# An even number of edge tiles for each node tile, two of them added in PSUM before one addition; a new order in the first stage

## The chip, the cores and the metric

The kernel runs on one core of a Trainium2 chip, in one launch. The metric is the device time of that core in microseconds (us). The engines are TensorE (PE in the profile, PEld its weight loads), VectorE (DVE), ScalarE (ACT), GpSimd (POOL) and SyncE (SP), which issues most transfers.

## What is computed

A graph network of four layers over 3125 nodes with 256 features, 53125 edges sorted by target node, all in float32. Each layer normalises, takes the positive part and adds its result to x.

```python
h = jnp.maximum(_layernorm(x, axis=-1), 0.0)
x = x + _L0_gnn_ref(h, L0_gnn_weight, src, dst, edge_weight)      # out[src] += w_e * (h @ W)[dst]
h = jnp.maximum(_layernorm(x, axis=-1), 0.0)
x = x + _L1_gnn_ref(h, L1_gnn_weight, src, dst, edge_type_8, edge_weight)  # out[dst] += w_e * (h[src] @ W[type])
h = jnp.maximum(_layernorm(x, axis=-1), 0.0)
x = x + _L2_gnn_ref(h, edge_index, batch0, ...)   # softmax attention over edges of a target, 8 heads, then a transformer's rest
h = jnp.maximum(_layernorm(x, axis=-1), 0.0)
x = x + _L3_gnn_ref(h, L3_gnn_W, L3_gnn_a, src, dst)   # softmax of leaky_relu(s1[src] + s2[dst]) over edges of a target
```

The comments on the right are in my words; a softmax of 8 heads runs over all edges of one target node.

## The kernel before

**Tiles.** Nodes lie in 25 node tiles of 128 (`NT`). Sorted edges lie in 416 blocks of 128 (`EC`). An edge tile is one block as seen by one node tile that has edges in it; a block on the border of two node tiles counts twice, so there are at most 440 edge tiles (`EU = EC + NT - 1`), and attention rounds up to 448 (`ET`). For each tile the kernel keeps the node tile that it belongs to (`own_d`), the local target of each edge (`ldst`), its source and its table row (`src_idx`, `rel_idx`); edges of a block that belong to another node tile get a local target outside 0 to 127 and so vanish in the one-hot matrix.

**Stages.** A list of functions runs in order, each with blocks in which every engine has its own written order, tied to the others by semaphores; a barrier of all engines stands at the end of each block.

- `constants_and_edges` (first stage) loads the five edge arrays, casts them, looks whether they are sorted, counts the edges of each node tile (25 steps on VectorE, L528), works out with small matmuls which block each tile reads (`cols`, `ge_d`, `block_of`, L536 to L560), gathers the blocks (GpSimd, L392), turns them on TensorE into `meta`, and writes the lists that later stages read: `ldst_seq`, `src_seq` and `planes` in DRAM. Layer 0's projection of x (`table`), on TensorE and ScalarE, stands inside the same block: TensorE does the projection ahead of the first small matmul (L471), for which L536 on VectorE waits. The block also loads X, takes its moments, and writes zeros to `partial` (four copies of the nodes).
- `add_by_source` (layer 0) goes through 440 tiles in groups of four (`G0`), ten groups to a loop pass. TensorE makes each tile's messages, ScalarE copies them from PSUM, VectorE makes the indices (`idx`, L945), and GpSimd adds them by indirect DMA into `partial` (L1005). Five groups of buffers (`R0`) go round.
- `sum_relations` (layer 1) goes through 440 tiles in groups of five (`G`). GpSimd gathers 128 rows of `rel_table` (L1058), TensorE multiplies them by a one-hot matrix that carries the weights (L1071), and VectorE adds the product of each tile to `acc` at its node tile (L1084).
- `attend` runs twice, tag `t2` for layer 2 and `t3` for layer 3, over 112 groups of four tiles, eight groups to a loop pass. For a group GpSimd gathers rows (L1204); TensorE brings the targets' values to the edges (`pE`, L1216); VectorE makes scores (L1411 and L1414, or L1417); every four groups a softmax over 16 tiles is done; VectorE weights the rows (L1427); TensorE sums them with a one-hot matrix (L1243); VectorE adds each tile's product to `acc` (L1377). VectorE's order within one step is written out in `work`: additions for the group weighted in the step before, scores of a new group, weighting of the next.

Between them stand projections, normalising, layer 2's output projection (tag `dO`) and its feed-forward part.

Of the kernel before, what the change touches and what calls it, by code (L numbers as in the profile page):

```python
# [33 lines left out]
G = 5  # L34
NG = 4
ITER = EU // (G * NG)
LONG = 16
ET = -(-EU // (2 * LONG)) * 2 * LONG
GA = 4
NA = 2 * LONG // GA  # L40
BODY = ET // (2 * LONG)
# [10 lines left out]
NG0 = 10  # L52
T0 = G0 * NG0
ITER0 = EU // T0
R0 = 5
ROWS = NTP * NP
SPARE = NT * NP
assert EU == ITER * G * NG and EU == ITER0 * T0 and NT == NF + 1 and LONG * H == P
# [18 lines left out]
def build(nc, x, src, dst, edge_type_8, edge_weight, L0_gnn_weight, L1_gnn_weight, L2_gnn_Wq, L2_gnn_Wk,  # L77
# [8 lines left out]
    edges = dram("edges", [EC, P * 4])  # L86
# [9 lines left out]
    with top:  # L96
# [31 lines left out]
        meta = sb(top, "meta", [P, ET, 4])  # L128
# [145 lines left out]
        def constants_and_edges():  # L274

            with ExitStack() as c:
# [19 lines left out]
                p_out = (p_own_s, p_own_d)  # L296
# [8 lines left out]
                seqt = sb(c, "seqt", [ET // 4, 3, 4, P])  # L305
                plane = sb(c, "plane", [ET // 4, 4, PLANE])
                s_planes, s_line, s_flat = (sem(c, "e_" + n) for n in ("planes", "line", "flat"))
                w0 = sb(c, "w0", [P, 2, D])
                stats = sb(c, "stats0", [NP, NTP, 6])
                h = sb(c, "h0", [NP, 2, D])  # L310
                hT = sb(c, "hT0", [P, 2, 2, NP])
                s_w0, s_st, s_sq, s_mom, s_acc, s_zero = (
                    sem(c, "e_" + n) for n in "w0 st sq mom acc zero".split())
                h_made, turned, hT_made, made, taken = ([sem(c, f"e_{n}{s}") for s in range(2)]
                                                        for n in "h_made turned hT_made made taken".split())
# [5 lines left out]

                with nc.Block() as block:
# [22 lines left out]
                    @block.sync  # L345
                    def _(sp):
                        last = (P - 1) * EC
# [5 lines left out]
                        sp.dma_start(nextn[0:P - 1, :], dst[1:last + 1].rearrange("(p e) -> p e", e=EC)).then_inc(s_in, 16)  # L353
                        sp.dma_start(nextn[P - 1:P, 0:E - last - 1], dst[last + 1:E].rearrange("(p e) -> p e", p=1)).then_inc(s_in, 16)
# [8 lines left out]
                    def _(dve):  # L363
# [5 lines left out]
                        go(v.memset(typn[:, :], 0))  # L369
                        go(v.memset(one[:, :], 1.0))  # L370
                        v.memset(wgt[:, :], 0.0).then_inc(s_load, 1)
                        dve.wait_ge(s_load, 1)
                        dve.wait_ge(s_in, 16 * 10)
# [11 lines left out]
                with nc.Block() as block:  # L385
                    @block.gpsimd
                    def _(pool):
                        g = nc.gpsimd
                        pool.wait_ge(s_off, 1)
                        pool.wait_ge(s_rows, 16)  # L390
# [5 lines left out]
                    @block.scalar  # L396
                    def _(act):
                        for s in range(2):
                            act.sem_inc(hT_made[s], 1)
                            act.sem_inc(taken[s], 1)  # L400
                        act.wait_ge(s_sq, 1)
                        nc.scalar.activation(rstd[:, :], rstd[:, :], ACT.Sqrt).then_inc(s_sq, 1)
                        act.wait_ge(s_mom, 1)

                        with act.Fori(0, NTP // 2) as it:
                            for s in range(2):
                                at = bass.ds(it * 2 + s, 1)
                                act.wait_ge(turned[s], it + 1)
                                nc.scalar.activation(h[:, s, :], X[:, at, :].rearrange("p t f -> p (t f)"), ACT.Relu,
                                                     bias=nmr[:, at], scale=rstd[:, at]).then_inc(h_made[s], 1)  # L410
                            for s in range(2):
                                act.wait_ge(turned[s], it + 2)
                                act.wait_ge(made[s], it + 1)
                                nc.scalar.activation(hT[:, s, :, :], p_meta[s][:, 0:2, 0:NP], ACT.Copy).then_inc(hT_made[s], 1)
                            for s in range(2):
                                act.wait_ge(made[s], it + 2)
                                nc.scalar.activation(table[:, bass.ds(it * 2 + s, 1), :].rearrange("p t f -> p (t f)"),
                                                     p_out[s][0:NP, 0:D], ACT.Copy).then_inc(taken[s], 1)

                    @block.sync  # L420
                    def _(sp):
                        sp.wait_ge(s_set, 1)
                        sp.wait_ge(s_acc, 1)
                        sp.dma_start(w0[:, :, :], L0_gnn_weight.rearrange("(k p) n -> p k n", p=P)).then_inc(s_w0, 16)
                        sp.dma_start(X[:, 0:NF, :], x[0:NF * NP, :].rearrange("(t p) f -> p t f", p=NP)).then_inc(s_x, 16)
                        sp.dma_start(X[0:LAST, NF, :], x[NF * NP:N, :]).then_inc(s_x, 16)
                        sp.wait_ge(s_fill, 1)
                        sp.dma_start(edges.rearrange("b (e f) -> (b e f)", f=4).rearrange("(p w) -> p w", p=P),
# [4 lines left out]
                        for k, seq in ((1, ldst_seq), (2, src_seq)):  # L433
                            sp.wait_ge(s_trc, k + 1)
                            for i in range(4):
                                sp.dma_start(seq[i * q * P:(i + 1) * q * P].rearrange("(p e) -> p e", e=P),
                                             seqt[:, k, i, :]).then_inc(s_seq, 16)
                        sp.wait_ge(s_planes, 1)
                        for i in range(4):
                            sp.dma_start(planes[i * q:(i + 1) * q, :], plane[:, i, :]).then_inc(s_seq, 16)  # L440
                        sp.wait_ge(s_x, 32)
                        sp.wait_ge(s_seq, 16 * 12)
                        sp.wait_ge(s_zero, 16 * G0)

                    @block.tensor
                    def _(pe):
                        mm = nc.tensor.matmul
                        for s in range(2):
                            pe.sem_inc(turned[s], 1)
                            pe.sem_inc(made[s], 1)  # L450
                        pe.wait_ge(s_w0, 16)
                        with pe.Fori(0, NTP // 2) as it:
                            for s in range(2):
                                pe.wait_ge(h_made[s], it + 1)
                                pe.wait_ge(hT_made[s], it + 1)
                                for k in range(2):
                                    ins = nc.tensor.transpose(p_meta[s][:, k, 0:NP], h[:, s, k * P:(k + 1) * P], ident[0:NP, 0:NP])
                                ins.then_inc(turned[s], 1)
# [576 lines left out]
        def sum_relations():  # L1035

            with ExitStack() as c:
# [8 lines left out]
                def product(q, i):  # L1046
                    return pM[q % 2][0:NP, i * D:(i + 1) * D]
# [602 lines left out]
```

## Time and profile before

| what | value |
|---|---|
| three timed runs | 4063.88, 4065.1, 4066.83 us (median 4065.1) |
| profiled execution | 4064.15 us, span 4062.4 us |
| mean granted TensorE clock | 0.724 of full |
| busy, share of the span | PE 62%, PEld 44%, DVE 57%, ACT 25%, POOL 52% |
| DMA | 475.10 MB, mean 117 GB/s |

Times in the profile are of one execution. A busy time says how long an engine had work in hand; the idle time ahead of an instruction is shown in brackets with what ended it. SPq is SyncE's issuing of a transfer. A fast granted clock of 1 is 2.4 GHz, 0.5 is 1.2 GHz, and a share between the two is a mixture of them.

### The profile page before, as it was taken

To read this page: it belongs to the slowest core of one execution; us is meant where nothing else is said; L and a number is where in the kernel's file an instruction comes from. 1 tells how busy PE (TensorE), PEld (TensorE's weight loads), DVE (VectorE), ACT (ScalarE), POOL (GpSimd) and SP (SyncE) were. 2 spreads that over 40 slices of the span, in tenths; PEclk is the share of its full clock that TensorE was granted. 3 is DMA by queue.
4 is the path that set the end of the run, shared out by engine and by line. 5 is a ranking of instruction groups with operands and counts; after the bars stand their busy time and mean duration, and the time that the engine had idled before them with its cause. 6 is when DMAs were issued, how large, how long until landed. Compare 5 with 4: busy or idle time off the path is not lost. (4 is left out here: it accounts for less than half of the span.)

```text
span 4062.4 us, 49442 instructions
## 1 busy us (share of the span) xinstructions
PE 2531.2 (62%) x8612; PEld 1804.2 (44%) x8613; DVE 2313.0 (57%) x5258; ACT 1020.6 (25%) x2645; POOL 2096.3 (52%) x1798
## 2 busy tenths in 40 slices
PE   1466666666095666647666666666573677777774
PEld 0344444444043444434444444444363465555553
DVE  2454444444334555553777777777635366666665
ACT  1232222222030000002222222222363332333231
POOL 0188888888206777742444444443000465565651
PEclk9776666666596776678888888888786765666666
DMA  2477777776653333324555555554000444444442
GB/s 98 137 107 102 102 102 103 102 101 86 152 242 118 105 105 105 104 73 156 170 159 161 162 161 162 160 163 127 21 0 8 135 124 114 121 119 119 117 116 59
DMA packets 258740, 475.10 MB, mean 117 GB/s; under 512 B 47708, under 2 KB 151430, under 8 KB 255366
## 3 DMA queue, kind: packets, MB, share of 16 engines
q0 software_dynamic: 142144, 298.04, 34.1%
q1 hardware_dynamic: 116550, 176.60, 13.3%
q14 instruction: 35, 0.29, 0.0%
q8 instruction: 11, 0.18, 0.0%
HBM read 360.15 MB, written 114.31 MB: 117 GB/s over the span
## 5 line engine op out<-in xcount | busy, mean ns | idle before, releaser
L1005 POOL DMA_INDIRECT partial<-msg,idx x440 | 712.9, 1620 | 178.1 <-DMA partial<-msg,idx 79.6
L1204 POOL DMA_INDIRECT t3rows<-wh_table,t3idx x448 | 490.1, 1094 | 556.1 <-DVE t3idx L1430 244.7
L1204 POOL DMA_INDIRECT t2rows<-kv_table,t2idx x448 | 451.2, 1007 | 570.0 <-PE t2pM L1243 264.5
L1058 POOL DMA_INDIRECT g1msg<-rel_table,g1idx x440 | 417.7, 949 | 322.0 <-DVE g1idx L1095 188.3
L1071 PE MATMUL g1pM<-g1msg,g1oh 128*128 128x256 f32 x880 | 338.8, 558 | 227.9 <-DMA g1msg<-rel_table,g1idx 166.0
L1243 PE MATMUL t3pM<-t3rows,t3oh 128*128 128x264 f32 x896 | 393.2, 613 | 118.1 <-DVE t3rows L1427 118.1
L968 PE MATMUL pE<-table,join 128*128 x880 | 380.4, 601 | 100.2 <-ACT join L981 97.2
L1243 PE MATMUL t2pM<-t2rows,t2oh 128*128 128x264 f32 x896 | 321.7, 519 | 166.0 <-DVE t2rows L1427 166.0
L1071 PEld LDWEIGHTS g1pM<-g1msg,g1oh 128*128 128x128 f32 x880 | 239.2, 282 | 327.9 <-DVE acc L1084 256.8
L1243 PEld LDWEIGHTS t3pM<-t3rows,t3oh 128*128 128x128 f32 x896 | 260.1, 304 | 199.2 <-issue 122.9
L1084 DVE TENSOR_TENSOR acc<-acc,g1pM 128x256 f32 x440 | 185.1, 421 | 247.6 <-PE g1pM L1071 188.9
L1377 DVE TENSOR_TENSOR acc<-acc,t3pM 128x264 f32 x448 | 192.3, 429 | 231.8 <-PE t3pM L1243 201.5
L1243 PEld LDWEIGHTS t2pM<-t2rows,t2oh 128*128 128x128 f32 x896 | 212.8, 254 | 240.8 <-issue 175.4
L968 PEld LDWEIGHTS pE<-table,join 128*128 128x128 f32 x880 | 216.5, 288 | 222.9 <-issue 203.6
L1377 DVE TENSOR_TENSOR acc<-acc,t2pM 128x264 f32 x448 | 192.3, 429 | 193.3 <-PE t2pM L1243 149.8
L961 PE MATMUL pJ<-same,ohw 128*128 128x128 f32 x880 | 173.5, 358 | 175.3 <-DVE ohw L934 174.3
L1216 PE MATMUL t2pE<-table,t2oht 128*128 x896 | 254.6, 434 | 25.0 <-DVE t2oht L1317 15.8
L961 PEld LDWEIGHTS pJ<-same,ohw 128*128 128x128 f32 x880 | 147.2, 253 | 242.2 <-DVE ohw L934 238.0
L945 DVE TENSOR_TENSOR idx<-where,spare 128x4 int32<-128x4 f32 x110 | 18.0, 164 | 415.9 <-DMA partial<-msg,idx 415.7
L987 ACT ACTIVATE msg<-pE 128x256 f32<-128x256 f32 x440 | 168.6, 383 | 291.6 <-PE pE L968 284.2
L1216 PEld LDWEIGHTS t2pE<-table,t2oht 128*128 128x128 f32 x896 | 196.1, 225 | 86.4 <-issue 51.2
L1216 PEld LDWEIGHTS t3pE<-table,t3oht 128*128 128x128 f32 x896 | 176.4, 275 | 36.9 <-issue 20.5
(334 smaller groups left out, 3940.6 us busy)
## 6 DMA issues: line engine op xcount, KB each, us to landing
t2bl<-ldst_seq SPq DMA_DIRECT2D x112, 256.0 KB, 5.4
t3bl<-ldst_seq SPq DMA_DIRECT2D x112, 256.0 KB, 4.0
bs<-src_seq SPq DMA_DIRECT2D x110, 256.0 KB, 3.9
rel_table<-ry SPq DMA_DIRECT2D x26, 1024.0 KB, 3.8
partial<-acc SPq DMA_DIRECT2D x4, 3328.0 KB
part<-partial SPq DMA_DIRECT2D x4, 3200.0 KB, 22.7
t2rows<-kv_table,t2idx POOLq DMA_INDIRECT x448, 3.7
t3rows<-wh_table,t3idx POOLq DMA_INDIRECT x448, 2.8
```

Of the source, the lines that this page charges most:

```text
L945: v.tensor_tensor(idx[:, q % R0, :], where[:, :], spare[:, :], ALU.add).then_inc(idx_made, 1)
L961: ins = nc.tensor.matmul(pJ[q % 2][:, i * P:(i + 1) * P], ohw[:, q % 2, i, :], same[:, q % 2, i, :], start=True, stop=True)
L968: nc.tensor.matmul(pE[n % 2][:, 0:D], join[:, q % 2, i * P:(i + 1) * P], table[:, bass.ds(own[i], 1), :], start=True, stop=True).then_inc( ...
L987: nc.scalar.activation(msg[:, q % R0, i, :], pE[n % 2][:, 0:D], ACT.Copy).then_inc(messaged, 1)
L1005: nc.gpsimd.indirect_dma_start(partial, bass.IndirectOffsetOnAxis(ap=idx[:, q % R0, i:i + 1], axis=0), msg[:, q % R0, i, :], None, compute ...
L1058: nc.gpsimd.indirect_dma_start(msg[:, q, i, :], None, rel_table, bass.IndirectOffsetOnAxis(ap=idx[:, q, i:i + 1], axis=0)).then_inc(filled ...
L1071: nc.tensor.matmul(product(q, i), oh[:, q * G + i, :], msg[:, q, i, :], start=True, stop=True).then_inc(summed, 1)
L1084: v.tensor_tensor(at, at, product(q, i).unsqueeze(1), ALU.add).then_inc(added, 1)
L1204: nc.gpsimd.indirect_dma_start(rows[:, k, i, :], None, table_of, bass.IndirectOffsetOnAxis(ap=idx[:, k, i:i + 1], axis=0)).then_inc(gather ...
L1216: ins = nc.tensor.matmul(pE[k % 2][:, i * front:(i + 1) * front], oht[:, k % 2, i * P:(i + 1) * P], table[:, bass.ds(own[i], 1), 0:front], ...
L1243: nc.tensor.matmul(product(g, i), oh[:, g % 4, i, :], rows[:, g, i, front:wide], start=True, stop=True).then_inc(summed, 1)
L1377: v.tensor_tensor(a, a, product(k - LAG, i).unsqueeze(1), ALU.add).then_inc(added, 1)
```

## The change

1. Every node tile gets an even number of edge tiles. The count per node tile is rounded up to even on VectorE (three more operations on `cols`); a surplus tile reads a blank block, the new last row of `edges`. There are 464 tiles (`ET`), in layers 0 and 1 too, where 440 were.
2. In layer 1 and in both attention layers the matmuls of two tiles, which now always belong to one node tile, accumulate into one bank of PSUM, and VectorE adds the sum once. Layer 1 goes in groups of four, not five; attention in 116 groups, not 112, with four groups behind the last loop pass; which bank a pair takes and which addition frees it is written out.
3. Layer 0 goes through 464 tiles with four groups to a loop pass and four groups of buffers.
4. In the first stage, each edge array is loaded in three parts (112 rows, 15 rows and the last), the targets first, the shifted targets (`nextn`) on ScalarE's queue; X and layer 0's weight are loaded in the first block; the moments of X come behind `block_of`; the stores of `ldst_seq`, `src_seq` and `planes` are issued by ScalarE; the weights of the edges get a tile of their own (`weight`), so that `meta` need not stay; and the projection of layer 0 leaves the block: `begin`, the new first stage, calls `constants_and_edges` and then the common `project`, and waits for the zeros of `partial` at its end.

```diff
-G = 5
+G = 4
-ET = -(-EU // (2 * LONG)) * 2 * LONG
+ET = -(-((EU + NT) // 2 * 2) // LONG) * LONG
+ITER = ET // (G * NG)
+GROUPS = ET // GA
+BODY = GROUPS // NA
-NG0 = 10
+NG0 = 4
-ITER0 = EU // T0
-R0 = 5
+ITER0 = ET // T0
+R0 = 4
...
+                even = 112
-                        for a, to in ((src, srcn), (dst, dstn), (edge_type_8, typn), (edge_weight, wgt)):
-                            sp.dma_start(to[0:P - 1, :], a[0:last].rearrange("(p e) -> p e", e=EC)).then_inc(s_in, 16)
+                        for a, to in ((dst, dstn), (src, srcn), (edge_type_8, typn), (edge_weight, wgt)):
+                            sp.dma_start(to[0:even, :], a[0:even * EC].rearrange("(p e) -> p e", e=EC)).then_inc(s_in, 16)
+                            sp.dma_start(to[even:P - 1, :], a[even * EC:last].rearrange("(p e) -> p e", e=EC)).then_inc(s_in, 16)
...
+                        sp.wait_ge(s_set, 1)
+                        sp.dma_start(w0[:, :, :], L0_gnn_weight.rearrange("(k p) n -> p k n", p=P)).then_inc(s_w0, 16)
+                        sp.dma_start(X[:, 0:NF, :], x[0:NF * NP, :].rearrange("(t p) f -> p t f", p=NP)).then_inc(s_x, 16)
+                        sp.dma_start(X[0:LAST, NF, :], x[NF * NP:N, :]).then_inc(s_x, 16)
+
+                    @block.scalar
+                    def _(act):
+                        act.wait_ge(s_load, 1)
+                        act.dma_start(nextn[0:even, :], dst[1:even * EC + 1].rearrange("(p e) -> p e", e=EC)).then_inc(s_in, 16)
...
+                        for k, seq in ((1, ldst_seq), (2, src_seq)):
+                            act.wait_ge(s_trc, k + 1)
+                            for i in range(4):
+                                act.dma_start(seq[i * q * P:(i + 1) * q * P].rearrange("(p e) -> p e", e=P),
+                                             seqt[:, k, i, :]).then_inc(s_seq, 16)
+                        act.wait_ge(s_planes, 1)
+                        for i in range(4):
+                            act.dma_start(planes[i * q:(i + 1) * q, :], plane[:, i, :]).then_inc(s_seq, 16)
...
-                        moments_on_vector(dve, X, stats, s_st, s_sq, go)
-                        dve.sem_inc(s_mom, 1)
...
+                        go(v.tensor_scalar(cols[:, 3:4], cols[:, 3:4], 0.5, 0.25, ALU.mult, ALU.add))
+                        go(v.tensor_scalar(cols[:, 3:4], cols[:, 3:4], MAGIC, -MAGIC, ALU.add, ALU.add))
+                        go(v.tensor_scalar(cols[:, 3:4], cols[:, 3:4], 2.0, None, ALU.mult))
...
+                        dve.wait_ge(s_x, 32)
+                        moments_on_vector(dve, X, stats, s_st, s_sq, go)
                         go(v.tensor_copy(own_d[:, :], p_own_d[0:1, 0:ET]))
...
+        def begin():
...
+                constants_and_edges(w0, s_w0, s_zero)
...
+                project("d0", whole(w0), D, 1, put, copies=1)
...
-                                pe.wait_ge(added, it * T + (q + 1) * G)
+                                pe.wait_ge(added, it * (T // 2) + (q + 1) * (G // 2))
                                 for i in range(G):
-                                    nc.tensor.matmul(product(q, i), oh[:, q * G + i, :], msg[:, q, i, :],
-                                                     start=True, stop=True).then_inc(summed, 1)
+                                    nc.tensor.matmul(product(q, i // 2), oh[:, q * G + i, :], msg[:, q, i, :],
+                                                     start=i % 2 == 0, stop=i % 2 == 1).then_inc(summed, 1)
...
-                            for i in range(G):
-                                dve.wait_ge(added, it * T + (q * G + i + 2 * G))
-                                at = acc[:, bass.ds(node_tile[i], 1), 0:D]
-                                v.tensor_tensor(at, at, product(q, i).unsqueeze(1), ALU.add).then_inc(added, 1)
+                            for pair in range(G // 2):
+                                dve.wait_ge(added, it * (T // 2) + (q * (G // 2) + pair + G))
+                                at = acc[:, bass.ds(node_tile[2 * pair], 1), 0:D]
+                                v.tensor_tensor(at, at, product(q, pair).unsqueeze(1), ALU.add).then_inc(added, 1)
...
+                def bank(k, pair):
+
+                    n = (k % NA) * 2 + pair
+                    return 1 if n == 2 * NA - 1 else n % 3
+
+                def free_after(k, pair):
+
+                    n = (k % NA) * 2 + pair
+                    return {1: 1, 2: 1, 2 * NA - 1: 1}.get(n, 2)
...
                                 for i in range(GA):
-                                    n = (k - LAG) * GA + i
-                                    need(pe, added, NA * GA, it, n - (1 if g == 0 and i < 2 else 2))
-                                    nc.tensor.matmul(product(g, i), oh[:, g % 4, i, :], rows[:, g, i, front:wide],
-                                                     start=True, stop=True).then_inc(summed, 1)
+                                    if i % 2 == 0:
+                                        need(pe, added, NA * 2, it, (k - LAG) * 2 + i // 2 - free_after(g, i // 2))
+                                    nc.tensor.matmul(product(g, i // 2), oh[:, g % 4, i, :], rows[:, g, i, front:wide],
+                                                     start=i % 2 == 0, stop=i % 2 == 1).then_inc(summed, 1)
...
-                                for i in range(GA):
-                                    n = (k - LAG) * GA + i
-                                    dve.wait_ge(summed, it * (NA * GA) + (n + 1))
-                                    need(dve, added, NA * GA, it, n)
-                                    a = acc[:, bass.ds(own[i], 1), :]
-                                    v.tensor_tensor(a, a, product(k - LAG, i).unsqueeze(1), ALU.add).then_inc(added, 1)
+                                for pair in range(2):
+                                    n = (k - LAG) * 2 + pair
+                                    dve.wait_ge(summed, it * (NA * GA) + (2 * n + 2))
+                                    need(dve, added, NA * 2, it, n)
+                                    a = acc[:, bass.ds(own[2 * pair], 1), :]
+                                    v.tensor_tensor(a, a, product(k - LAG, pair).unsqueeze(1), ALU.add).then_inc(added, 1)
```

## Rows read from the trace of the kernel before

**Rows 1.** Busy time by stretch: from:to, length, PE, PEld, DVE, ACT, POOL, PEclk, DMA.
```profile
0.00:184.15 184.15, 52.49 (x208) 32.77 (x209) 59.95 (x161) 35.61 (x80) 12.67 (x20) 0.89 0.34 115
184.15:1051.50 867.35, 553.68 (x1760) 363.76 (x1760) 376.17 (x770) 234.27 (x550) 712.94 (x440) 0.66 0.71 100
...
1893.00:2880.00 987.00, 624.18 (x2128) 449.47 (x2128) 756.97 (x1469) 264.13 (x757) 451.24 (x448) 0.83 0.54 156
...
3184.70:4036.00 851.30, 605.59 (x2128) 486.14 (x2128) 525.20 (x1385) 264.03 (x757) 490.15 (x448) 0.60 0.42 114
```

**Rows 2.** Line L1005, layer 0's scatters, and who waited for them (us, times).
```profile
L1005 POOL DMA_INDIRECT partial<-msg,idx x440: 1542/1542/2052, 195.7 to 1041.0; - x147
...
  DVE idx L945: 415.7, 103
```

**Rows 3.** Line L1058, layer 1's gathers, and two of their waits (us, times).
```profile
L1058 POOL DMA_INDIRECT g1msg<-rel_table,g1idx x440: 942/946/1050, 1230.8 to 1781.3; - x147
...
  PE g1pM L1071: 9.4, 31
  DVE g1idx L1085: 7.0, 23
```

**Rows 4.** Timeline of VectorE, end of layer 1: start, length, instruction, wait ahead.
```profile
1789.12 2.67 DVE L1084 TENSOR_TENSOR acc<-acc,g1pM 128x256 f32 x5 [4.15 <-PE g1pM L1071]
```

**Rows 5.** Line L1427, the weightings: ns min/median/max, first and last start.
```profile
L1427 DVE TENSOR_TENSOR t2rows<-t2rows,t2pcols x112: 1239/1249/1259, 1935.8 to 2874.2; 128x1056 f32<-128x1056 f32 x112
L1427 DVE TENSOR_TENSOR t3rows<-t3rows,t3pcols x112: 1237/1251/1301, 3220.2 to 4029.1; 128x1056 f32<-128x1056 f32 x112
```

**Rows 6.** Timelines of TensorE and VectorE in layer 2: two steps, last adds.
```profile
2304.97 3.88 PE L1243 MATMUL t2pM<-t2rows,t2oh 128*128 128x264 f32 x8 [0.80 <-DVE t2rows L1427]
...
2308.99 0.43 DVE L1377 TENSOR_TENSOR acc<-acc,t2pM 128x264 f32 x1 [0.45 <-PE t2pM L1243]
...
2322.14 2.05 PE L1243 MATMUL t2pM<-t2rows,t2oh 128*128 128x264 f32 x8 [2.67 <-DVE t2rows L1427]
...
2324.92 0.43 DVE L1377 TENSOR_TENSOR acc<-acc,t2pM 128x264 f32 x1 [0.21 <-DVE acc L1377]
```

**Rows 7.** Timelines of the same engines in layer 3: one step.
```profile
3609.99 3.04 PE L1243 MATMUL t3pM<-t3rows,t3oh 128*128 128x264 f32 x8 [1.31 <-DVE t3rows L1427]
...
3613.17 0.43 DVE L1377 TENSOR_TENSOR acc<-acc,t3pM 128x264 f32 x1 [0.45 <-PE t3pM L1243]
```

**Rows 8.** Waits of the whole trace: us in total, times, longest us.
```profile
DVE acc L1377 <- PE t3pM L1243: 201.5, 373, 1.4
```

**Rows 9.** The page's groups: busy, mean ns of one, idle time ahead.
```profile
L1243 PE MATMUL t3pM<-t3rows,t3oh 128*128 128x264 f32 x896 | 393.2, 613 | 118.1 <-DVE t3rows L1427 118.1
...
L1243 PE MATMUL t2pM<-t2rows,t2oh 128*128 128x264 f32 x896 | 321.7, 519 | 166.0 <-DVE t2rows L1427 166.0
```

**Rows 10.** Timelines of SyncE's queue and VectorE in the first stage.
```profile
7.32 8.38 SPq L351 DMA_DIRECT2D dstn<-in_dst  x1
...
49.56 0.38 DVE L374 CAST srcf<-srcn 128x416 f32<-128x416 int32 x1 [45.38 <-DMA nextn<-in_dst]
...
56.26 0.48 DVE L510 MEMSET X<- 128x512 f32 x1 [3.32 <-PEq L117]
...
70.82 8.72 DVE L145 BATCH_NORM_STATS2 stats<-X 128x6 f32<-128x256 f32 x26 [14.07 <-DMA X<-in_x]
...
81.91 0.38 DVE L517 TENSOR_SCALAR bind<-dstf 128x416 f32<-128x416 f32 x1
...
139.17 0.15 DVE L536 COPY cols<-p_col 25x1 f32<-25x1 f32 x1 [26.38 <-PE p_col L471]
...
155.09 1.77 DVE L565 COPY meta<-p_meta 128x448 f32<-128x448 f32 x2 [7.58 <-PE p_meta L488]
...
177.94 1.77 SPq L440 DMA_DIRECT2D planes<-plane  x4
```

**Rows 11.** Line L720, passes of layer 2's output projection: first and last start.
```profile
L720 PE MATMUL dOpO<-wo,dOhT x104: 379/379/789, 2896.4 to 2933.3; 128*128 128x256 f32 x104
```

More of the change, by code:

```diff
@@ L127, in build @@
         own_d = sb(top, "own_d", [1, ET], I32)
-        meta = sb(top, "meta", [P, ET, 4])
+        weight = sb(top, "weight", [P, ET])
         rel_idx = sb(top, "rel_idx", [P, ET + 2 * LONG], I32)
@@ L305, in constants_and_edges @@
                 seqt = sb(c, "seqt", [ET // 4, 3, 4, P])
+                blank_block = sb(c, "blank_block", [1, P, 4])
+                meta = sb(c, "meta", [P, ET, 4])
                 plane = sb(c, "plane", [ET // 4, 4, PLANE])
                 s_planes, s_line, s_flat = (sem(c, "e_" + n) for n in ("planes", "line", "flat"))
-                w0 = sb(c, "w0", [P, 2, D])
                 stats = sb(c, "stats0", [NP, NTP, 6])
[L310 to L315, printed above, removed]
+                s_st, s_sq = (sem(c, "e_" + n) for n in "st sq".split())
                 srcn, dstn, typn, nextn = (sb(c, n, [P, EC], I32) for n in ("srcn", "dstn", "typn", "nextn"))
@@ L320, in constants_and_edges @@
                             "set in const ch pe cnt end rows seq x blk off ready tr trc fill m mc".split())
+                even = 112
+                last = (P - 1) * EC
                 with nc.Block() as block:
@@ L447, in _ @@
                         mm = nc.tensor.matmul
[L448 to L458, printed above, removed]
-                            for s in range(2):
-                                pe.wait_ge(hT_made[s], it + 2)
-                                pe.wait_ge(taken[s], it + 1)
-                                for k in range(2):
-                                    ins = mm(p_out[s][0:NP, 0:D], hT[:, s, k, :], w0[:, k, :], start=k == 0, stop=k == 1)
-                                ins.then_inc(made[s], 1)
-                        for s in range(2):
-                            pe.wait_ge(taken[s], NTP // 2 + 1)
-                            pe.wait_ge(hT_made[s], NTP // 2 + 1)
                         pe.wait_ge(s_cnt, 1)
@@ L569, in _ @@
                         go(v.tensor_copy(rel_idx[:, 0:ET], meta[:, :, 0]))
+                        go(v.tensor_copy(weight[:, :], meta[:, :, 2]))
                         go(v.memset(rel_idx[:, ET:ET + 2 * LONG], 0))
@@ L765, in _, with put @@
                                 sp.wait_ge(s_d[s], stores * 16 * (NTP // 2) + 1)
+        def begin():
+            with ExitStack() as c:
+                w0 = sb(c, "w0", [P, 2, D])
+                s_w0, s_zero = sem(c, "w0_in"), sem(c, "zero_in")
+                constants_and_edges(w0, s_w0, s_zero)
+                with nc.Block() as block:
+                    @block.tensor
+                    def _(pe):
+                        pe.wait_ge(s_w0, 16)
+                def put(who, eng, it, s, pO, made, taken, stored):
+                    if who == "act":
+                        eng.wait_ge(made[s], it + 2)
+                        nc.scalar.activation(table[:, bass.ds(it * 2 + s, 1), :].rearrange("p t f -> p (t f)"),
+                                             pO[s][0:NP, 0:D], ACT.Copy).then_inc(taken[s], 1)
+                project("d0", whole(w0), D, 1, put, copies=1)
+                with nc.Block() as block:
+                    @block.sync
+                    def _(sp):
+                        sp.wait_ge(s_zero, 16 * G0)
         def whole(wt):
@@ L1040, in sum_relations @@
                 idx = sb(c, "g1idx", [P, NG, G], I32)
-                pM = [ps(c, f"g1pM{i}", [P, 3 * 512]) for i in range(2)]
+                pM = [ps(c, f"g1pM{i}", [P, 2 * 512]) for i in range(2)]
                 filled = [sem(c, f"g1filled{q}") for q in range(NG)]
@@ L1173, in steps @@
                             work(it, k - 1)
-                    for k in range(LAG + 1):
-                        work(BODY, k - 1)
+                    for k in range(GROUPS % NA + LAG + 1):
+                        work(BODY + k // NA, k % NA - 1)
                 with nc.Block() as block:
@@ L1617, in _ @@
                         sp.wait_ge(s_o, 16 * (len(cuts) + 1))
-        stages = [constants_and_edges,
+        stages = [begin,
                   add_by_source,
```

86 lines of the change are left out of this document (25 added, 61 removed).

## The prediction

> **What bounds the kernel now.** I read the busy times by stage first, to see which engine fills each stage; then the lines of that engine, for the price of one tile; then the steps in which two engines alternate, for what ends last. The profiled execution took 4064.15 us, 4062.4 of it span and 1.75 around it; the median of the three runs is 4065.1, so the sum below, made against 4064.15, stands 1 us under it.
>
> In layer 0 (`add_by_source`) GpSimd is busy 712.94 of 867.35 us, VectorE only 376.17 [rows 1]. The scatters begin at 195.7 and the last at 1041.0, so 845.3/439 = 1.925 us a tile, and VectorE waits 415.7 us for them to land [rows 2]: it is far ahead, and GpSimd with its transfers sets the time. Layer 1 (`sum_relations`) has the same picture: gathers from 1230.8 to 1781.3, 550.5/439 = 1.254 a tile, with little waiting for other engines [rows 3].
>
> In the two attention layers no engine is full; VectorE, 756.97 of 987 us in layer 2, is nearest [rows 1]. The weighting (L1427), one for each group of four tiles, shows the pace: 112 from 1935.8 to 2874.2 are 938.4/111 = 8.454 a group in layer 2, and 808.9/111 = 7.287 in layer 3 [rows 5]. One step is a chain: the weighting on VectorE, eight passes of TensorE (two a tile), the last of four adds (L1377), and only behind it VectorE's dots and the next weighting. In the step at 2304.97 TensorE ends at 2308.85 and the last add starts 0.14 later, having waited for TensorE; in the step at 2322.14 TensorE is quicker, ends at 2324.19, and the last add starts at 2324.92, 0.73 later, queued behind its three fellows [rows 6]. The first three adds thus lie inside TensorE's time, wholly in slow steps and all but 0.6 us in quick ones.
>
> The first stage, 184.15 us [rows 1], is a chain on VectorE with four holes: the edge loads (the first cast waits 45.38 and starts at 49.56), the load of X (14.07), layer 0's projection (26.38 ahead of L536) and the gather of blocks (7.58 ahead of L565) [rows 10].
>
> **The change part by part.**
>
> *24 more tiles in layer 0:* 24 × 1.925 = **+46.2**. A blank tile issues its scatter like any other. Four groups of buffers in place of five let VectorE run one group (7.7 us) less ahead; its work is 376.17/110 = 3.4 us a group [rows 1], less than half of GpSimd's 7.7, so the idle 415.7 us hide the loss and I price it at nothing. Without that cover each of 116 groups would pay VectorE's 3.4 us too, 397 us, a bound that the waiting excludes.
>
> *24 more in layer 1:* 24 × 1.254 = +30.1. Behind the last gather, which starts at 1781.3 [rows 3], there remain one group's matmuls and adds, the last five from 1789.12 to 1791.79 [rows 4], some 9.5 us after the gather is issued. One tile of five less is −1.9 and half the adds −0.5 more at the very end: −2.4. **+27.7.** The other adds saved are worth nothing, as GpSimd seldom waits for either engine: 9.4 us for TensorE and 7.0 for VectorE's indices [rows 3]. If those 16.4 went too, 11.3 would be left; without the shorter end it is 30.1.
>
> *Layer 2: 116 groups, two adds in each.* Four groups more are 4 × 8.454 = +33.8. What is saved is only how late the last add comes: it can start 0.14 behind TensorE, so 0 in a slow step and 0.73 − 0.14 = 0.59 in a quick one. A round of four groups has about two of each, 1.3 us in all, and 29 rounds give −37.7. **−3.9** together. Bounds: nothing saved, +33.8; all of the adds' time saved, rival B. That two matmuls which add into one bank of PSUM cost more than two into different ones is not shown for this line; the projections do it for the two halves of a weight at 379 ns a pass [rows 11], quicker than the 519 here [rows 9] though 256 columns stand beside 264, so I take no difference.
>
> *Layer 3.* TensorE's granted clock is 0.60 of full against 0.83 in layer 2 [rows 1], a pass takes 613 ns against 519 [rows 9], and the adds keep within it: the step at 3609.99 ends at 3613.03 and the last add starts at 3613.17, 0.14 later [rows 7]. Of 448 adds 373 wait for TensorE [rows 8]; for the few late ones I take a tenth of layer 2's saving, 3.8. So 4 × 7.287 = 29.1, less 3.8: **+25.3**, bounds 29.1 and, at layer 2's saving, −8.6.
>
> *First stage.* A load of 127 rows takes SP 8.38 us to issue, some 66 ns a row, and four such stand ahead of the last. Cut into 112 + 15 + 1, with `nextn` on ScalarE's queue, I take them to go like the stores of 112 rows, four of which are issued in 1.77 [rows 10]; the first cast then starts near 12, **−37.5** (−35 to −39.5). X is loaded in the same block: its wait goes, **−14.1**. The moments with their memset (70.82 to 81.91, 11.1 us) move behind L560, where VectorE waits 7.58 for the gather anyway: **−7.6**. The projection leaves the chain: 26.38 less one matmul's answer, **−26.0**. It comes back behind the stage as `project("d0")`, which I price by layer 2's output projection: its passes run from 2896.4 to 2933.3 [rows 11], with the first transposes ahead and the last additions behind some 39.5 us, and I add one for the normalising and 3.3 for one more boundary, what stands ahead of the first memset of the block that follows the flag [rows 10]: **+43.8**. Three operations on `cols`, a copy of the weights and 464 columns for 448: **+1.9**. The stores of `seqt` and `plane` have 116 rows: if four engines share a store, 29 × 66 ns × 4 = 7.7 us against 1.77, **+5** (rounded down) on the last. Sum: **−34.5** (−26 to −42, but for rival E).
>
> By the Trainium skill ("DMA: Bandwidth & Descriptors", section "Why a DMA increments its semaphore by 16 and not by 1") a transfer spreads over the largest number of engines, up to 16, that divides its rows: one for 127, 16 for 112, four for 116. The trace agrees on the 127-row loads, at 66 ns a row in series. The rule speaks for the loads' new cut and against the stores of 116 rows, and by it the stores would cost those 5 us.
>
> **Sum.** −34.5 + 46.2 + 27.7 − 3.9 + 25.3 = +60.8, and 4064.15 + 60.8 = **4125**.
>
> **The rivals.**
>
> B, *the adds' own time counts.* 216 adds fewer at 0.429 us are −92.7 in each attention layer: layer 2 33.8 − 92.7 = −58.9, layer 3 −63.6, and the whole −34.5 + 46.2 + 27.7 − 58.9 − 63.6 = −83.1: **3981**, faster. For it: VectorE is the fullest engine. Against: the last add starts 0.14 behind TensorE in slow steps. It decides from 0.26 us a step beyond what I take, as 232 steps × 0.26 = 60.
>
> C, *TensorE's clock rises in layer 3.* Were passes there to take layer 2's 519 ns, not 613, eight would save 0.75 and 116 groups 87: **4038**. For it: TensorE no longer waits for an add before it fills a bank again. Against: the steps keep their length, so TensorE's pauses do too.
>
> D, *layer 2 saves nothing*, as TensorE slows in the quick steps: 37.7 more, **4163**.
>
> E, *the first stage gives nothing*: stores of 116 rows go one row at a time, 4 × 116 × 66 ns = 30.6 us for the planes in place of 1.77, and the eight stores ahead of them in the same queue, of a third of the bytes, push them back by some 8: about 32 beyond the +5, so −2.5 is left: **4157**.
>
> **How the numbers follow.** A, the sum, has 0.66 (its own range 4098 to 4150: the first stage's bounds and some 18 either way in the attention layers), B 0.11, C 0.07, D 0.09, E 0.07. B and C, 0.18, are left out of the range; D and E lie inside: 4085 to 4172. A measurement of this kernel can tell about 0.2%, 8 us, from no change. Faster: B and C, 0.18; within 8 us, mixtures of C with D or E, 0.05; slower 0.77.
>
> **What would show it.** The first scatter near 161 in place of 195.7, and 464 of them 1.925 apart; gathers of layer 1 still 1.254 apart; weightings 8.1 apart in layer 2 and 7.25 in layer 3, with the last add 0.14 behind TensorE in every step; the first cast near 12, the wait ahead of L536 gone, and some 44 us of projection before the first load of layer 0 near 150. I am wrong if weightings come closer than 7.9 and 7.0, if a granted clock moves by over 0.05, or if the stores of `plane` take over 15 us.

## The result and the profile after

The changed kernel takes 4135.8 us (median of 4 runs, 4127.52 to 4142.61) against 4064.49 before: ratio 1.0179, with a 95% interval of 1.015 to 1.0208. It is slower by 71 us, where the sum said 61. The profiled execution, span 4127.5, is at the lower end of its runs; it is 65.1 us longer than the profiled one of before (4062.4), and these 65.1 are what the stages below divide among them.

Busy times by stretch of the kernel after, columns as in [rows 1]; the cuts lie at the first load of layer 0, its last scatter, and the ends of the two attention layers:

```profile
0.00:153.45 153.45, 50.34 (x208) 33.28 (x209) 73.09 (x193) 25.63 (x54) 13.98 (x20) 1.00 0.43 138
153.45:1065.00 911.55, 578.15 (x1856) 381.98 (x1856) 396.36 (x812) 247.60 (x580) 751.15 (x464) 0.67 0.71 101
...
1937.60:2910.00 972.40, 603.52 (x2204) 458.98 (x2204) 683.46 (x1289) 273.35 (x784) 493.94 (x464) 0.84 0.57 164
3213.00:4101.00 888.00, 634.50 (x2204) 510.01 (x2204) 442.38 (x1202) 273.30 (x784) 511.39 (x464) 0.59 0.43 114
```

The scatters, the gathers of layer 1 and the weightings after; they answer to [rows 2, 3, 5]:

```profile
L993 POOL DMA_INDIRECT partial<-msg,idx x464: 1546/1550/2118, 165.0 to 1055.7; - x155
...
L1046 POOL DMA_INDIRECT g1msg<-rel_table,g1idx x464: 942/947/1064, 1240.5 to 1821.7; - x155
...
L1425 DVE TENSOR_TENSOR t2rows<-t2rows,t2pcols x116: 1240/1248/1259, 1980.5 to 2905.0; 128x1056 f32<-128x1056 f32 x116
L1425 DVE TENSOR_TENSOR t3rows<-t3rows,t3pcols x116: 1237/1252/1259, 3249.9 to 4095.8; 128x1056 f32<-128x1056 f32 x116
```

From first and last starts, the 65 us divide so (predicted, then measured):

| part | predicted | measured | from |
|---|---|---|---|
| up to the first scatter | −34.5 | −30.7 | 165.0 against 195.7 |
| layer 0's scatters | +46.2 | +45.4 | 890.7 against 845.3 |
| last scatter to layer 1's first gather | 0 | −5.0 | 184.8 against 189.8 |
| layer 1's gathers | +30.1 | +30.7 | 581.2 against 550.5 |
| last gather to last addition's end | −2.4 | +4.5 | 15.0 against 10.5 |
| layer 2, first to last weighting | −3.9 | −13.9 | 924.5 against 938.4 |
| layer 3, first to last weighting | +25.3 | +37.0 | 845.9 against 808.9 |
| the rest | 0 | −2.9 | 65.1 less the rows above |

A tile still costs 890.7/463 = 1.924 in layer 0 and 581.2/463 = 1.255 in layer 1. A group of four takes 924.5/115 = 8.039 in layer 2 and 845.9/115 = 7.356 in layer 3.

The first stage after, on VectorE and the two issuing queues, for [rows 10]:

```profile
9.98 0.58 DVE L384 CAST srcf<-srcn 128x416 f32<-128x416 int32 x1 [4.27 <-DMA wgt<-in_edge_weight]
...
21.80 0.38 DVE L477 TENSOR_SCALAR bind<-bind 128x416 f32<-128x416 f32 x1 [4.10 <-issue]
...
52.78 0.15 DVE L495 COPY cols<-p_col 25x1 f32<-25x1 f32 x1 [0.55 <-PE p_col L436]
...
76.08 1.82 DVE L530 COPY meta<-p_meta 128x464 f32<-128x464 f32 x2 [3.19 <-PE p_meta L453]
...
99.82 2.50 ACTq L417 DMA_DIRECT2D planes<-plane  x4
...
103.17 0.62 DVE L581 TENSOR_TENSOR closed<-starts,p_own_s 1x464 f32<-1x464 f32 x1
111.92 1.09 ACT L643 ACTIVATE d0h<-X,nmr,rstd 128x256 f32<-128x256 f32 x2 [40.94 <-PEq L662]
```

The first cast starts at 10, not 49.6, and L495 no longer waits for a projection. Three holes are left in the chain: 4.10 us ahead of L477, which nothing in the profile ends; 3.19 behind the gather of blocks, though the moments fill 11 us ahead of it; and 8.13 from VectorE's end at 103.79 to the projection's first operation, of which the sum had 5 for the stores. The first load of layer 0 is issued at 153.45.

One quick step of layer 2 and one of layer 3 after, TensorE's eight passes and the two additions, for [rows 6, 7]:

```profile
2316.17 2.04 PE L1241 MATMUL t2pM<-t2rows,t2oh 128*128 128x264 f32 x8 [1.78 <-DVE t2rows L1425]
...
2317.57 0.43 DVE L1375 TENSOR_TENSOR acc<-acc,t2pM 128x264 f32 x1 [1.14 <-PE t2pM L1241]
2318.45 0.43 DVE L1375 TENSOR_TENSOR acc<-acc,t2pM 128x264 f32 x1 [0.45 <-PE t2pM L1241]
...
3610.41 3.75 PE L1241 MATMUL t3pM<-t3rows,t3oh 128*128 128x264 f32 x8 [1.66 <-DVE t3rows L1425]
...
3612.57 0.43 DVE L1375 TENSOR_TENSOR acc<-acc,t3pM 128x264 f32 x1 [1.49 <-PE t3pM L1241]
3614.39 0.43 DVE L1375 TENSOR_TENSOR acc<-acc,t3pM 128x264 f32 x1 [1.39 <-PE t3pM L1241]
```

In both steps the last addition waits for TensorE and starts 0.23 to 0.24 behind its end (2318.45 − 2318.21; 3614.39 − 3614.16). Over all 116 groups of a layer the mean is 0.226 in layer 2 and 0.225 in layer 3, from 0.145 to 0.266. Before, that was 0.73 in quick steps and 0.14 in slow ones. In each layer 230 of the 232 additions wait for TensorE:

```profile
DVE acc L1375 <- PE t3pM L1241: 343.0, 230, 2.7
DVE acc L1375 <- PE t2pM L1241: 250.2, 230, 2.3
```

### The profile page after: what moved, and what is told of

The parts are those of the page before. It is cut to its first block and busy times, and to the rows that moved or that the text cites. A ratio compares the mean times of both kernels' runs of the same rounds, so it can differ in the third digit from the quotient of the medians.

```text
span 4127.5 us, 49305 instructions
## 1 busy us (share of the span) xinstructions
PE 2556.8 (62%) x8908; PEld 1845.8 (45%) x8909; DVE 2110.7 (51%) x4813; ACT 1042.6 (25%) x2703; POOL 2223.2 (54%) x1878
## 5 line engine op out<-in xcount | busy, mean ns | idle before, releaser
L993 POOL DMA_INDIRECT partial<-msg,idx x464 | 751.1, 1619 | 238.8 <-ACT msg L975 112.4
L1202 POOL DMA_INDIRECT t3rows<-wh_table,t3idx x464 | 511.4, 1102 | 571.6 <-DVE t3idx L1428 244.7
L1202 POOL DMA_INDIRECT t2rows<-kv_table,t2idx x464 | 493.9, 1065 | 517.7 <-PE t2pM L1241 218.4
L1046 POOL DMA_INDIRECT g1msg<-rel_table,g1idx x464 | 441.1, 951 | 324.4 <-DVE g1idx L1083 183.3
L1241 PE MATMUL t3pM<-t3rows,t3oh 128*128 128x264 f32 x928 | 409.9, 616 | 122.9 <-DVE t3rows L1425 122.9
L956 PE MATMUL pE<-table,join 128*128 x928 | 393.3, 590 | 108.6 <-ACT join L969 105.0
L949 PE MATMUL pJ<-same,ohw 128*128 128x128 f32 x928 | 185.1, 361 | 193.4 <-DVE ohw L922 193.0
L1072 DVE TENSOR_TENSOR acc<-acc,g1pM 128x256 f32 x232 | 97.7, 421 | 363.5 <-PE g1pM L1059 346.0
L1375 DVE TENSOR_TENSOR acc<-acc,t3pM 128x264 f32 x232 | 99.5, 429 | 346.5 <-PE t3pM L1241 343.0
L1375 DVE TENSOR_TENSOR acc<-acc,t2pM 128x264 f32 x232 | 99.5, 429 | 252.7 <-PE t2pM L1241 250.2
L1214 PEld LDWEIGHTS t3pE<-table,t3oht 128*128 128x128 f32 x928 | 187.3, 281 | 37.5 <-issue 19.0
```

Of the source, the lines that this page charges most:

```text
L949: ins = nc.tensor.matmul(pJ[q % 2][:, i * P:(i + 1) * P], ohw[:, q % 2, i, :], same[:, q % 2, i, :], start=True, stop=True)
L956: nc.tensor.matmul(pE[n % 2][:, 0:D], join[:, q % 2, i * P:(i + 1) * P], table[:, bass.ds(own[i], 1), :], start=True, stop=True).then_inc( ...
L993: nc.gpsimd.indirect_dma_start(partial, bass.IndirectOffsetOnAxis(ap=idx[:, q % R0, i:i + 1], axis=0), msg[:, q % R0, i, :], None, compute ...
L1046: nc.gpsimd.indirect_dma_start(msg[:, q, i, :], None, rel_table, bass.IndirectOffsetOnAxis(ap=idx[:, q, i:i + 1], axis=0)).then_inc(filled ...
L1072: v.tensor_tensor(at, at, product(q, pair).unsqueeze(1), ALU.add).then_inc(added, 1)
L1202: nc.gpsimd.indirect_dma_start(rows[:, k, i, :], None, table_of, bass.IndirectOffsetOnAxis(ap=idx[:, k, i:i + 1], axis=0)).then_inc(gather ...
```

## The experiments

Below, "the first scatter" and the like are read from each run's trace as in the table above.

**The first stage alone.** The changed first stage, but the tiles, matmuls and additions of before:

```diff
-G = 4
+G = 5
-ET = -(-((EU + NT) // 2 * 2) // LONG) * LONG
+ET = -(-EU // (2 * LONG)) * 2 * LONG
...
-                                                     start=i % 2 == 0, stop=i % 2 == 1).then_inc(summed, 1)
+                                                     start=True, stop=True).then_inc(summed, 1)
```

> The first stage as changed; tiles (440 and 448) and one addition a tile as before. Theory of the sum: the first scatter comes some 31 us earlier than before and every later stage takes what it took before, so 4064.5 - 31 = about 4033; stores of 112 rows may give one or two more. Rival, the first stage gives nothing because its work only moves: 4064. Second rival, the move disturbs later stages (bigger gap ahead of layer 1, another clock): the stage is 31 shorter but the total is less than 20 shorter.

Measured: 4024.81 us, ratio 0.9906 (0.989 to 0.9923). The first scatter comes at 155.6, 40.1 earlier than before and 9.4 earlier than in the changed kernel; the later stages are within 3 us of before. So the first stage gives more than the sum said, and 464 tiles take part of it back. The last operation of the edge stage and the first of the projection here:

```profile
99.07 0.60 DVE L577 TENSOR_TENSOR closed<-starts,p_own_s 1x448 f32<-1x448 f32 x1
102.40 1.09 ACT L639 ACTIVATE d0h<-X,nmr,rstd 128x256 f32<-128x256 f32 x2 [31.98 <-PEq L658]
```

2.73 us lie between them, not 8.13. Rows of a quarter of the tiles are 112 here, 116 there.

**Stores of 116 rows cut in two.**

```diff
-                            act.dma_start(planes[i * q:(i + 1) * q, :], plane[:, i, :]).then_inc(s_seq, 16)
+                            for a, b in ((0, even), (even, q)):
+                                act.dma_start(planes[i * q + a:i * q + b, :], plane[a:b, i, :]).then_inc(s_seq, 16)
```

The stores of `ldst_seq` and `src_seq` are cut alike.

> The changed kernel, with each store of 116 rows cut into 112 and 4 rows. Theory that 116 rows go over fewer engines: from VectorE's last operation of the edge stage to the first of the projection 8.1 us fall to about 3 (2.7 with 112 rows alone), the first scatter comes 5 earlier, the total is 5 less. Rival, the end of the stage is late for the block boundary alone: nothing changes, or twelve more issues make it 4 longer.

```profile
103.19 0.62 DVE L583 TENSOR_TENSOR closed<-starts,p_own_s 1x464 f32<-1x464 f32 x1
106.50 1.09 ACT L645 ACTIVATE d0h<-X,nmr,rstd 128x256 f32<-128x256 f32 x2 [35.87 <-PEq L664]
```

2.69 us in place of 8.13, although twice as many stores are issued; the first scatter comes at 159.7, 5.3 earlier. The median is 4132.55 us (4125.71 to 4144.32), too wide to show 5 us by itself. The price of stores of 116 rows is shown: 5.4 us. By a rule of the Trainium skill ("DMA: Bandwidth & Descriptors", section "Why a DMA increments its semaphore by 16 and not by 1") 116 rows go over four engines. The 5 us that the prediction worked out on that footing agree in size with these 5.4; no view here shows the engines themselves. Of the other 4 us of the 9.4, 3.2 lie in the gather of blocks: its first matmul starts 14.3 behind `block_of` in the changed kernel (74.93 − 60.67) and 11.1 with 112 rows (71.22 − 60.11). What that gather costs is taken up below.

**Layer 0's projection back in the edge stage**, the moments ahead of the counting:

```diff
+                        dve.wait_ge(s_x, 32)
+                        moments_on_vector(dve, X, stats, s_st, s_sq, go)
+                        dve.sem_inc(s_mom, 1)
                         n0 = go.n
...
-                project("d0", whole(w0), D, 1, put, copies=1)
```

> The changed kernel with layer 0's projection put back into the edge stage, ahead of the first small matmul, and the moments ahead of the counting; X is loaded early as in the changed kernel. Theory of the chain: the projection runs under the counting from about 36 to 92, the first small matmul waits for it until 92 instead of 53, then the same chain follows without the 47 us behind it: first loads of layer 0 near 147 in place of 153, 6 us less. Rival, the move out of the stage was worth what the sum's two terms say apart from the early loads (-26 in the chain, +44 behind it, so a loss of 18): 18 us less. Second rival, it was a gain: the stage gets longer.

Measured: the first scatter at 161.2, 3.8 earlier; 4132.85 us. The same edit on the kernel with the first stage alone:

> The first stage as changed with the tiles and additions of before, and layer 0's projection back inside the edge stage. Theory that the projection's move itself cost some 4 us: the first scatter comes near 151 in place of 155.6, the total is 4 less than the run with the first stage alone, about 4021. Rival, with 112-row stores nothing waits behind the stage and the move is worth nothing: 155.6 and 4025.

The first scatter comes at 151.8 (155.6), the total is 4020.59 us, ratio 0.9886 (0.987 to 0.9903): the lowest median here of a version that serves any graph. So taking the projection out of the chain won nothing: its 26 us of waiting came back as a stage of its own, and the gain of the first stage is all in the loads of the edges and of X.

These two runs also show what the gather of blocks costs. The stretch from `block_of` to the first matmul on the gathered blocks, columns as in [rows 1], in four kernels: before, the first stage alone, the changed kernel with the projection inside, and the changed kernel:

```profile
146.17:153.96 7.79, 0.00 (x0) 0.00 (x1) 1.31 (x3) 0.00 (x0) 3.91 (x4) 0.50 0.42 118
60.11:71.22 11.11, 0.00 (x1) 0.01 (x1) 10.54 (x36) 0.23 (x1) 3.91 (x4) 1.00 0.95 309
100.23:111.37 11.14, 0.00 (x0) 0.00 (x0) 1.34 (x3) 0.00 (x0) 5.20 (x4) 0.50 0.29 86
60.67:74.93 14.26, 0.00 (x1) 0.00 (x1) 11.62 (x37) 0.23 (x1) 5.21 (x4) 1.00 0.80 228
```

The first two gather 112 rows, the last two 116. In the first and third the zeros of `partial` have been written by then; in the second and fourth they still fill the DMA engines (the last two columns are the DMA engines' busy share and GB/s). So 116 rows cost 3.2 to 3.4 us. Another 3.1 to 3.3 come when the gather stands so early that it meets the zeros; the moments of X run beside it in the same two kernels, and the two were not tried apart. VectorE is busy until 72.89 in the changed kernel, so that one of these delays alone is hidden, as in the first stage alone (the copy of `meta` follows at 72.35 without a wait); only both together leave the hole of 3.19.

**464 tiles without pairs.** One matmul group and one addition a tile, everything else as changed (the last lines of the first diff, and the additions of before).

> 464 tiles and the new first stage, but one matmul group and one addition a tile in layers 1 to 3. Theory that the additions lie inside TensorE's time: layer 2 goes back to 8.45 a group (+48 beside the changed kernel), layer 3 to about 7.29 (-8), layer 1 within 3: about 4176. Rival, the additions' own time counts: 232 x 0.429 more in each attention layer, +199, 4335. Second rival, adding two matmuls in PSUM slows layer 3 much: layer 3 falls by 20 or more here and the total is below 4150.

```profile
L1415 DVE TENSOR_TENSOR t2rows<-t2rows,t2pcols x116: 1237/1249/1259, 1980.0 to 2952.6; 128x1056 f32<-128x1056 f32 x116
L1415 DVE TENSOR_TENSOR t3rows<-t3rows,t3pcols x116: 1237/1253/1294, 3298.0 to 4134.7; 128x1056 f32<-128x1056 f32 x116
```

Measured: 4167.41 us, where 4176 was expected and 4335 by the rival. Layer 2 takes 972.6/115 = 8.457 a group, just the price of before; layer 3 836.7/115 = 7.276. At equal tiles the pairs are thus worth −48 in layer 2, +9 in layer 3, and nothing in layer 1's gathers (580.8 against 581.2): some 39 us in the profiled executions, 32 by the medians. The 464 tiles cost 143 beside the first stage alone (4167.41 − 4024.81), about 8 of them ahead of the first scatter.

**The second matmul overwrites the first** (half of the messages of layers 1 to 3 are left out):

```diff
-                                                     start=i % 2 == 0, stop=i % 2 == 1).then_inc(summed, 1)
+                                                     start=True, stop=True).then_inc(summed, 1)
```

> The changed kernel, but the second matmul of each pair overwrites the first (each tile starts its sum anew), so half of the messages of layers 1 to 3 are left out. Theory that in layer 3 the last addition starts later behind TensorE (0.23 us, not 0.15) because VectorE now waits a whole pair, not because of the sum in PSUM: 0.23 stays, step lengths stay within 0.03 (8.04 and 7.34), total within 8 of the changed kernel. Rival, summing in PSUM costs: the gap goes back to 0.15 and layer 3 to 7.28, 7 to 10 us less.

Measured: 4138.99 us (2 runs); layer 3 takes 845.7 us, and its last addition still starts 0.23 behind TensorE (mean over 116 groups). A pass of layer 3 takes 617 ns in the mean, 616 in the changed kernel. Summing in PSUM thus costs nothing that can be seen. The later start goes with waiting for the pair; why such a wait ends later was not tried. In layer 2 TensorE's eight passes took 2.84 in the mean, 2.72 in the changed kernel, and the layer 938.5 us.

**Layer 3 alone without pairs.**

```diff
+                pairs = tag != "t3"
+                each = 2 if pairs else GA
...
-                                for pair in range(2):
+                                for j in range(each):
```

> The changed kernel with one matmul group and one addition a tile in layer 3 alone; layers 1 and 2 keep their pairs. Theory that pairs cost layer 3 some 0.07 us a group: 7.28 a group, 6 to 9 us less than the changed kernel. Rival, the difference between 7.29 and 7.36 was a matter of the granted clock of one run: the layer's time stays within 4.

Measured: 4125.39 us. Layer 3 takes 836.0 us, 7.270 a group; the five runs of 464 tiles with pairs, the overwriting one among them, lie at 842.4 to 846.5. The loss by pairs in layer 3, 6 to 10 us, is shown for 464 tiles; for 448 see the last run.

**Blank tiles spread over rows.** These edges need 446 tiles, so 18 of the 464 stand at the end. Only tiles past the last block read the blank block (L523 takes the smaller of the counted block and the last row of `edges`), and its 128 gathered rows were one and the same, row 0. A surplus tile further up reads no blank block, contrary to the list of changes, but the next block of edges, all of which lie outside its node tile and vanish.

```diff
+                        go(v.tensor_copy(blank_block[:, :, 0], iota_f[0:1, :]))
+                        go(v.tensor_copy(blank_block[:, :, 3], iota_f[0:1, :]))
```

> The changed kernel, with the blank block's table rows and sources spread over rows 0 to 127, where all 128 were row 0. With these edges 446 tiles are needed, so 18 blank tiles stand at the end of the lists. Theory that gathers of one row land late: the time from layer 1's last gather to its last addition falls from 15 to about 10 us, total 5 us less, all else equal. Rival, groups of four end late by their order: 15 us stay, total unchanged.

Layer 1's last matmuls of the changed kernel, then of this one (the last gathers are issued at 1821.70 and 1822.32):

```profile
1818.76 3.52 PE L1059 MATMUL g1pM<-g1msg,g1oh 128*128 128x256 f32 x8 [3.21 <-DMA g1msg<-rel_table,g1idx]
1825.65 3.49 PE L1059 MATMUL g1pM<-g1msg,g1oh 128*128 128x256 f32 x8 [3.37 <-DMA g1msg<-rel_table,g1idx]
1831.96 3.64 PE L1059 MATMUL g1pM<-g1msg,g1oh 128*128 128x256 f32 x8 [2.82 <-DMA g1msg<-rel_table,g1idx]
```

```profile
1820.31 1.99 PE L1061 MATMUL g1pM<-g1msg,g1oh 128*128 128x256 f32 x8 [1.59 <-DMA g1msg<-rel_table,g1idx]
1825.24 3.67 PE L1061 MATMUL g1pM<-g1msg,g1oh 128*128 128x256 f32 x8 [2.95 <-DMA g1msg<-rel_table,g1idx]
```

A group's matmuls start 3.0 behind its last gather's issue in the steady state of both. In the last five groups of the changed kernel that grows to 3.8, 5.5, 7.1, 9.0 and 10.3; with rows spread it stays at 3.0. From last gather to last addition's end 7.7 us pass in place of 15.0. The median is 4124.43 us.

**448 tiles**, enough for these edges, not for every graph:

```diff
-ET = -(-((EU + NT) // 2 * 2) // LONG) * LONG
+ET = 448
```

> The changed kernel with 448 tiles in place of 464: enough for these edges (446), not for every graph. Theory that tiles have a fixed price: 16 x 1.924 + 16 x 1.255 + 4 x 8.04 + 4 x 7.36 = 112 us less than the changed kernel, about 4023, below the kernel before. Beside the run with the first stage alone it shows what pairing is worth at about equal tiles: layer 2 shorter by 111 x 0.41 = 46, layer 3 longer by 8. Rival, the price of blank tiles is largely hidden: less than 60 us are saved, 4075 or more.

```profile
L1425 DVE TENSOR_TENSOR t2rows<-t2rows,t2pcols x112: 1237/1248/1259, 1914.2 to 2822.6; 128x1056 f32<-128x1056 f32 x112
L1425 DVE TENSOR_TENSOR t3rows<-t3rows,t3pcols x112: 1237/1253/1260, 3167.4 to 3963.5; 128x1056 f32<-128x1056 f32 x112
```

Measured: 3998.04 us, ratio 0.9841 (0.9825 to 0.9858), 138 less than the changed kernel where 112 were expected; 10 more come from 112-row stores and gathers, 6 from the blank tail. The attention layers missed their prices both ways: layer 2 gave 16 us and not 32 (8.184 a group), layer 3 gave 50 and not 29 (7.173 a group, with a granted clock of 0.65 in that stretch, not 0.60). The second half of the expectation missed too. Beside the first stage alone, which has the same 448 tiles there, layer 2 is shorter by 27 and not 46 (908.4 against 935.8), and layer 3 is shorter by 15 where a loss of 8 was expected (796.1 against 811.1). To see what set the clock of layer 3:

> 448 tiles, pairs in layers 1 and 2, one addition a tile in layer 3. With 448 tiles and pairs layer 3 took 7.17 a group at a granted clock of 0.65, with 464 and pairs 7.33 to 7.36 at 0.60. Theory that the pairs cost layer 3 0.07 a group at equal clock: if the clock falls back to 0.60 the layer takes 7.28 a group and the total is 10 more than the paired run, about 4008. Rival, the number of tiles set the clock: 0.65 stays, the layer goes below 7.15 a group, and the total is 5 to 8 less, about 3992.

Measured: 3995.59 us (3992.42 to 4007.28); layer 3 7.262 a group at 0.62. The pace is nearly the theory's, the total nearly the rival's, as layer 2 ran 8 us shorter than in the paired run. With 448 tiles layer 3 is thus 10 us shorter with pairs than without (796.1 against 806.2, one profiled execution each), where with 464 it was 6 to 10 longer. The sign goes with the granted clock, and what lifts the clock there stays open.

## Why the prediction came out as it did

The medians came out 10 us above the sum and the profiled executions 4. That is partly luck: layer 2 missed by −10 and layer 3 by +12, which cancel, as do smaller misses.

*Layers 0 and 1 are set by GpSimd's tiles.* Right, to a microsecond: +45.4 for 46.2 and +30.7 for 30.1, and fewer additions changed nothing in layer 1.

*Layer 1's end gets shorter by 2.4.* Wrong in sign (+4.5). "A blank tile issues its scatter like any other" was carried over to gathers, without asking which rows a blank tile reads. With the rows spread the end is 2.8 shorter than before, as the step had it; the 7.3 between are the one row that all blank tiles read.

*The additions lie inside TensorE's time (layer 2).* The mechanism is right: rival B would have wanted 199 us between the kernels with and without pairs, and 32 were measured. The size was off: I took a start 0.14 behind TensorE, and it is 0.23. I also wrote 1.3 us a round for two quick steps of 0.59, which make 1.18. Over all steps the last start went from 0.472 behind TensorE's end to 0.226, so 116 × 0.246 = 28.5 us, below the 37.7 of the sum; the remaining 19 of the 48 were in TensorE's passes, which took 2.72 a step for 2.89 without pairs, and which the sum held equal. In the other paired runs of 464 tiles the layer took 928 to 938 us, so that these 19 shrink to between 6 and 16. Why the passes took less is not shown.

*Layer 3 pays four groups, less 3.8.* Here the step that failed is the saving: with pairs the last addition starts 0.225 behind TensorE (0.178 before), a loss of 116 × 0.047 = 5.5, and the passes took 3.53 for 3.51. So it is plus 8 and not minus 3.8; the four groups alone were +27 (836.4, mean of the two runs without pairs, against 809), near the 29.1 of the sum. With 448 tiles and a higher clock the sign was the other.

*First stage −34.5.* −30.7, by errors that partly cancel. Loads gave 39.6 (37.5 taken). The wait for X and the moments gave 25.0 ahead of `bind` (25.2 taken), but 6.5 came back behind `block_of` where 3.5 were taken: the sum kept the gather as it was, though it has 116 rows now and stands earlier. The chain ahead of `cols` gave only 21.8 of the 26.0, since VectorE stood 4.1 us idle at 17.7 for nothing that the profile shows. The added operations cost the 1.9 taken, and the +5 for the stores was right (5.4; 5.3 at the first scatter). That the projection costs more behind the stage than it freed (+43.8 against −26.0) was in the sum. From VectorE's last operation to the first load of layer 0 47.3 us more pass than before, 41.9 without the stores.

One row behind the loads was misread. The 8.38 us are not the issuing of 127 rows but of the one row left over (L351); the 127-row loads are L350:

```profile
15.74 0.24 SPq L350 DMA_DIRECT2D typn<-in_edge_type  x1
16.03 7.97 SPq L351 DMA_DIRECT2D typn<-in_edge_type  x1
24.04 0.25 SPq L350 DMA_DIRECT2D wgt<-in_edge_weight  x1
```

The 66 ns a row came out nearly right all the same, as the queue goes from one array to the next in 8.30 us (24.04 − 15.74), 65 ns for each of 127 rows.

*Not foreseen:* 5.0 us between layer 0's last scatter and layer 1. The first load of `collect` comes 6.5 behind the last scatter's start, where 11.3 were needed before; the runs of 440 tiles keep 188 to 190, those of 448 and 464 184 to 186. The last tiles are blank in the latter, and the buffers fewer. With 448 tiles, of which two stand past the 446, the load still comes 7.6 behind the scatter, which speaks for the buffers; the two were not tried apart.

## What to carry to other kernels

Before halving an operation, look at what its last instance waits for: only the time by which it comes behind the other engine can be saved, and a coarser wait may start later than a finer one did (0.23 us behind TensorE for a pair, 0.15 for single tiles that waited). Price the padding that such a change needs in every stage that walks the list, and ask what the padding reads: 24 tiles (16 in the attention layers) cost 143 us here, and pairs gave back 32. Try the parts of a mixed change apart: the first stage alone is 36 us faster than before.

## What the runs showed of the hardware

Gathers whose 128 rows are all one row of DRAM land late: the wait from issue to use grew by some 1.6 us with each group of four, up to 10.3 us against 3.0, and fell back to 3.0 when the rows were 128 different ones. Behind stores of 116 rows the next block's first operation came 8.13 us after VectorE's end, and 2.69 when each store was cut into 112 and 4 rows. A two-matmul sum in PSUM took the same time as two sums of one (616 and 617 ns a pass in layer 3).
